# One scaling of the values moved to ScalarE, with reordered work at the start, in the last attention, in the experts' first steps and at the end

## The edit

VectorE writes only the cosine copy of the values; ScalarE writes the sine copy (`values_sine`), a job behind. The first three key blocks of the first front start with the product of the high halves, before the low half of x is there, and three warming products fewer stand ahead of them. In the last attention the first block table is read after sum 8 and the norm is applied after sum 13 (before: ahead of masking 6, after sum 12). In the experts' first steps the last turning comes behind two first layers, and the last norm, gate, ranks and table come one block later. At the end the planes are loaded and added one after the other, and the last store is split in two.

```diff
+SINE_AT = {_j + 1: _m for _j, _m in V_AT.items()}
-BUSY_ROWS, BUSY_SUMS, BUSY_HALVES = 9, 4, 6
+BUSY_ROWS, BUSY_SUMS, BUSY_HALVES = 9, 4, 3
-LATE_ROWS_AT = {1: ..., 2: ..., 5: ((NU - 1, 0), (NU - 1, 1)), 6: ((NU - 1, 2),), 7: ((NU - 1, 3),)}
+LATE_ROWS_AT = {1: ..., 2: ..., 6: ((NU - 1, 0), (NU - 1, 1)), 7: ((NU - 1, 2),), 8: ((NU - 1, 3),)}
@@ sync, end
-            for k in range(NS):
-                sp.dma_start(zin[:, 0, k * SC:(k + 1) * SC, :], zv[:, 0, k * SC:(k + 1) * SC, :]).then_inc(zin_in[k], 16)
-            for k in (1, 3):
-                sp.wait_ge(out_ok, k + 1)
-                sp.dma_start(ov[:, k * SC:(k + 1) * SC, :], acc[:, k * SC:(k + 1) * SC, :]).then_inc(stored, 16)
+            for a in range(2):
+                for k in (0, 2):
+                    sp.dma_start(zin[:, a, k * SC:(k + 1) * SC, :], zv[:, a, k * SC:(k + 1) * SC, :]
+                                 ).then_inc(zin_in[a][k], 16)
+            for first, last in ((SC, 2 * SC), (NC - SC, NC - 2)):
+                sp.wait_ge(out_ok, -(-last // SC))
+                sp.dma_start(ov[:, first:last, :], acc[:, first:last, :]).then_inc(stored, 16)
@@ scalar
+            def values_sine(i, m):
+                act.wait_ge(v_add, i * V_JOBS + m + 1)
+                act.activation(vcs[:, m // 2, (m % 2) * 8:(m % 2) * 8 + 8, 1, 0:DH],
+                               vb[:, m % 2, :].rearrange("p (h d) -> p h d", d=DH), ACT.Copy,
+                               scale=rot[:, 1, i * SC + m // 2:i * SC + m // 2 + 1]).then_inc(v_sin, 1)
 front:          act.activation(dst, ps[:, j % 4, :], ACT.Relu, bias=bcols[:, col:col + 1]).then_inc(big_ok, 1)
+                    if j in SINE_AT:
+                        values_sine(i, SINE_AT[j])
...
                 keys(i, 0)
+                values_sine(i, V_JOBS - 1)
@@ scalar, experts
             hidden(0)
-            turn_out(NS - 1, SC - 1)
             share(NS - 1)
             hidden(1)
+            turn_out(NS - 1, SC - 1)
             hidden(2)
+            hidden(3)
             y_turned(NS, 7)
-            hidden(3)
             hidden(4)
+            hidden(5)
             share(NS)
@@ scalar, end: as sync, for k in (1, 3), and stores (0, SC), (2 * SC, 3 * SC), (NC - 2, NC)
@@ vector, values
-                for s in range(2):
-                    last = dve.tensor_scalar(vcs[:, m // 2, ..., s, 0:DH], vb[:, m % 2, :]..., rot[:, s, ...], None, ALU.mult)
-                last.then_inc(v_rot, 1)
+                dve.tensor_scalar(vcs[:, m // 2, ..., 0, 0:DH], vb[:, m % 2, :]..., rot[:, 0, ...], None, ALU.mult).then_inc(v_rot, 1)
@@ vector, last attention
-                    if i == NS - 1 and p == 6:
-                        table(0)
-                        if i == NS - 1 and n == GROUPS - 4:
+                        if i == NS - 1 and n == 8:
+                            table(0)
+                        if i == NS - 1 and n == GROUPS - 3:
                             normed2(i)
@@ vector, end
+            def add_results(a, k):
+                dve.wait_ge(zin_in[a][k], 16)
+                if a == 1:
+                    dve.wait_ge(sum_ok, k + 1)
+                tile = acc[:, k * SC:(k + 1) * SC, :]
+                dve.tensor_tensor(tile, tile, zin[:, a, k * SC:(k + 1) * SC, :], ALU.add
+                                  ).then_inc(out_ok if a == 1 else sum_ok, 1)
@@ vector, experts: weighed(0) ahead of the last norm's stats; normed2, best_two, places,
   match_blocks and table of the last unit each one block later
@@ tensor
+            def first_blocks(count):
+                pe.wait_ge(xThi_ok, 1)
+                for b in range(count):
+                    mm(ps[:, b, :], w_hi[1][:, b * P:(b + 1) * P], xT_hi[:], start=True, stop=False)
+                pe.wait_ge(xTlo_ok, 1)
+                for b in range(count):
+                    mm(ps[:, b, :], w_hi[1][:, b * P:(b + 1) * P], xT_lo[:], start=False, stop=False)
+                    if b == 0:
+                        pe.wait_ge(wlo_ok, 1)
+                    mm(ps[:, b, :], w_lo[1][:, b * P:(b + 1) * P], xT_hi[:], start=False, stop=True).then_inc(big_ps, 1)
@@ tensor, experts
-            hidden(0)
+            first = pe.value_load(tab[0:1, 0, 0:1], min_val=0, max_val=E - 1)
             pe.wait_ge(tcs_ok, NS * GROUPS)
             pe.wait_ge(st_ok, NS * GROUPS)
             gate(NS - 1, 5)
-            turn_out(NS - 1, SC - 1)
+            hidden(0)
             block_rows(2)
             hidden(1)
+            turn_out(NS - 1, SC - 1)
+            down(0, first)
             project(NS - 1, SC - 1)
             ranks(NS - 1)
-            down(0)
             step(1)
+            step(2)
             pe.wait_ge(x2_ok, NS * SC)
             turn_y(NS, 7)
-            step(2)
-            gate(NS, 7)
             step(3)
+            gate(NS, 7)
             step(4)
-            ranks(NS, 7)
             step(5)
+            ranks(NS, 7)
+            step(6)
             pe.wait_ge(cnt_ok, NU)
             blocks_before(1, 6)
-            step(6)
             step(7)
-            block_table(1, 6)
             step(8)
-            step(9)
+            block_table(1, 6)
```

More of the change, by code:

```diff
@@ L87 @@
 RESULTS_AT = {3: (0, 1), 4: (2,), 8: (3, 4), 9: (5,), 10: (6, 7), 11: (8,), 12: (9, 10), 13: (11,), 14: (12, 13)}
-LATE_ROWS_AT = {1: ((NU - 2, 2),), 2: ((NU - 2, 3),), 5: ((NU - 1, 0), (NU - 1, 1)), 6: ((NU - 1, 2),), 7: ((NU - 1, 3),)}
+LATE_ROWS_AT = {1: ((NU - 2, 2),), 2: ((NU - 2, 3),), 6: ((NU - 1, 0), (NU - 1, 1)), 7: ((NU - 1, 2),), 8: ((NU - 1, 3),)}
 PACED = 14
@@ L228, in moe_block @@
         z_out = [sem(f"z_out{k}") for k in range(ZR)]
-        zin_in = [sem(f"zin_in{k}") for k in range(NS)]
+        zin_in = [[sem(f"zin_in{a}_{k}") for k in range(NS)] for a in range(2)]
         tri_in = sem("tri_in")
@@ L258, in moe_block @@
         v_rot = sem("v_rot")
+        v_sin = sem("v_sin")
         kn_ps = sem("kn_ps")
@@ L411, in _ @@
                 sp.wait_ge(z_out[k], 16 * len(range(k, NB, ZR)))
-            for k in range(NS):
-                sp.dma_start(zin[:, 0, k * SC:(k + 1) * SC, :], zv[:, 0, k * SC:(k + 1) * SC, :]).then_inc(zin_in[k], 16)
-            for k in (1, 3):
-                sp.wait_ge(out_ok, k + 1)
-                sp.dma_start(ov[:, k * SC:(k + 1) * SC, :], acc[:, k * SC:(k + 1) * SC, :]).then_inc(stored, 16)
-            sp.wait_ge(stored, 16 * NS)
+            for a in range(2):
[5 more added lines that the diff above has]
+                sp.dma_start(ov[:, first:last, :], acc[:, first:last, :]).then_inc(stored, 16)
+            sp.wait_ge(stored, 16 * (NS + 1))
         @block.gpsimd
@@ L605, in out_sums @@
                     act.wait_ge(v_rot, i * V_JOBS + V_JOBS)
+                    act.wait_ge(v_sin, i * V_JOBS + V_JOBS)
                 if n >= 2:
@@ L657, in _ @@
             hidden(0)
-            turn_out(NS - 1, SC - 1)
             share(NS - 1)
             hidden(1)
+            turn_out(NS - 1, SC - 1)
             hidden(2)
+            hidden(3)
             y_turned(NS, 7)
-            hidden(3)
             hidden(4)
+            hidden(5)
             share(NS)
-            for b in range(5, NB):
+            for b in range(6, NB):
                 hidden(b)
@@ L670, in _ @@
                 act.wait_ge(z_out[k], 16 * len(range(k, NB, ZR)))
[L671 to L675, removed]
+            for a in range(2):
+                for k in (1, 3):
+                    act.dma_start(zin[:, a, k * SC:(k + 1) * SC, :], zv[:, a, k * SC:(k + 1) * SC, :]
+                                  ).then_inc(zin_in[a][k], 16)
+            for first, last in ((0, SC), (2 * SC, 3 * SC), (NC - 2, NC)):
+                act.wait_ge(out_ok, -(-last // SC))
+                act.dma_start(ov[:, first:last, :], acc[:, first:last, :]).then_inc(stored, 16)
         @block.vector
@@ L717, in values @@
                     dve.wait_ge(v_rot, i * V_JOBS + m - 1)
+                    dve.wait_ge(v_sin, i * V_JOBS + m - 1)
                 dve.tensor_tensor(vb[:, m % 2, :], ps[:, 4, :], bv_all[:, (m % 2) * 512:(m % 2) * 512 + 512],
@@ L720, in values @@
                 dve.wait_ge(v_add, i * V_JOBS + m + 1)
-                for s in range(2):
-                    last = dve.tensor_scalar(vcs[:, m // 2, (m % 2) * 8:(m % 2) * 8 + 8, s, 0:DH],
-                                             vb[:, m % 2, :].rearrange("p (h d) -> p h d", d=DH),
-                                             rot[:, s, i * SC + m // 2:i * SC + m // 2 + 1], None, ALU.mult)
-                last.then_inc(v_rot, 1)
+                dve.tensor_scalar(vcs[:, m // 2, (m % 2) * 8:(m % 2) * 8 + 8, 0, 0:DH],
+                                  vb[:, m % 2, :].rearrange("p (h d) -> p h d", d=DH),
+                                  rot[:, 0, i * SC + m // 2:i * SC + m // 2 + 1], None, ALU.mult).then_inc(v_rot, 1)
             def front(i, tail):
@@ L1004, in weighed @@
                                   ).then_inc(z_ok, 1)
-            def add_results(k):
```

(67 more changed lines are left out.)

## The program it belongs to

```python
# attention, on layernorm(x)
Q, K = relu(x @ Wq + bq), relu(x @ Wk + bk);  V = x @ Wv + bv
angles = pi / (2 * 512) * arange(512)          # the kernel: one sequence of 2048
def step(carry, inp):                          # scan over positions
    S_cos, S_sin = S_cos + kc[:, None] * v, S_sin + ks[:, None] * v
    z_cos, z_sin = z_cos + kc, z_sin + ks
    num = qc @ S_cos + qs @ S_sin;  den = max(sum(qc * z_cos + qs * z_sin), 1e-6)
    return num / den
x = x + out.reshape(T, 1024) @ Wo + bo
# experts, on layernorm(x)
top_w, top_idx = top_k(xf @ gate_w, 2);  top_w = softmax(top_w)
h = gelu(xf @ w1[e] + b1[e]);  y = h @ w2[e] + b2[e]
x = x + sum over the two experts of top_w * y
```

## Baseline

| | |
|---|---|
| Median of three runs | 363.3 us (363.23 to 363.57) |
| Profiled execution: own time, span | 363.52 us, 361.7 us |
| Granted TensorE clock, mean | 0.983 of full speed |
| Busy: PE, PEld | 338.2 us (94%), 307.0 us (85%) |
| Busy: DVE, ACT, POOL | 232.5 (64%), 157.2 (43%), 130.1 us (36%) |
| Chain that ended last | PE 82%, DVE 9%, DMA 3%, issue 2% |

### One profiled run, no edit

One profiled execution on the slowest core, in us unless ns is written; L12 is line 12 of the kernel. 1 busy time (PEld: TensorE's weight loads), 2 busy tenths in 40 slices (PEclk: granted clock), 3 DMA queues, 4 the chain that ended last, 5 costly groups with the idle time before them and its releaser, 6 DMA issues.

```text
span 361.7 us, 11471 instructions
## 1 busy us (share of the span) xinstructions
PE 338.2 (94%) x4381; PEld 307.0 (85%) x4381; DVE 232.5 (64%) x742; ACT 157.2 (43%) x369; POOL 130.1 (36%) x130
## 2 busy tenths in 40 slices
PE   7999999999999999999999999999999999999910
PEld 7788999888899988889998878998889899999910
DVE  4778985478766547886654789756656555555416
ACT  4664442455244245534414553432345555655600
POOL 4000833210186321017732010645137676555430
PEclk9999999999999999999999999999999999999985
DMA  7953332430001000000100006100556677676128
GB/s 257 324 216 138 143 140 91 181 130 11 17 19 50 17 2 2 1 11 26 52 12 8 0 3 204 48 28 26 159 155 195 190 207 235 209 196 190 35 81 268
DMA packets 32773, 38.67 MB, mean 107 GB/s; under 512 B 4139, under 2 KB 25024, under 8 KB 31696
## 3 DMA queue, kind: packets, MB, share of 16 engines
q1 hardware_dynamic: 27248, 31.90, 28.0%
q0 software_dynamic: 2272, 4.46, 3.7%
q10 hardware_dynamic: 3200, 1.58, 1.5%
HBM read 22.91 MB, written 15.47 MB: 106 GB/s over the span
## 4 chain that ended last, share of the span: by engine, by line
PE 82%; DVE 9%; DMA 3%; issue 2%; POOL 1%; ACT 1%; ACTq 0%; DVEq 0%; POOLq 0%
PE ps L1176 9%; PE ps L1374 9%; PE ps L1128 9%; PE ps L1359 9%; PE ps L1218 8%; PE ps L1155 8%; PE ps L1183 7%; PE ps L1060 6%; PE ps L1062 6%; PE ps L1061 6%; DMA zin<-zbuf 2%; PE ps L1208 2%; PE ps L1137 2%; PE ps L1346 1%; DVE am L755 1%
## 5 line engine op out<-in xcount | busy, mean ns | idle before, releaser
L651 ACT ACTIVATE hT<-ps,b1t 128x128 f32<-128x128 f32 x156 | 44.5, 368 | 35.1 <-PE ps L1359 35.1
L441 POOL TENSOR_TENSOR on<-tcs,rden 128x1024 f32<-128x1024 f32 x16 | 30.4, 1903 | 81.0 <-DVE rden L778 81.0
L483 POOL DMA_INDIRECT ybuf<-yr,slot x32 | 31.8, 994 | 66.2 <-DVE yr L850 31.1
L608 ACT ACTIVATE os<-ps 128x260 f32<-128x260 f32 x64 | 24.8, 388 | 65.4 <-PE ps L1183 65.4
L765 DVE TENSOR_TENSOR state<-ps,state 128x260 f32<-128x260 f32 x64 | 27.4, 428 | 38.0 <-ACT os L608 35.9
L524 POOL DMA_INDIRECT zbuf<-z,tokens x39 | 38.4, 984 | 27.5 <-DVE z L1003 23.0
L1374 PE MATMUL ps<-w_sb,hT 128*128 x312 | 41.8, 277 | 0.6 <-DVE zs L999 0.4
L1176 PE MATMUL ps<-vcs,am 128*64 128x65 f32 x1024 | 42.2, 225 | 0.0
L1359 PE MATMUL ps<-xb,w1b 128*128 128x128 f32 x312 | 41.8, 277 | 0.1
L1176 PEld LDWEIGHTS ps<-vcs,am 128*64 128x64 f32 x1024 | 36.8, 137 | 3.9 <-issue 0.2
L755 DVE TENSOR_TENSOR am<-ps,pair 128x1024 f32<-128x1024 f32 x32 | 38.6, 1207 | 1.8 <-PE ps L1128 1.8
(11 more groups left out here) (120 smaller groups left out, 560.6 us busy)
## 6 DMA issues: line engine op xcount, KB each, us to landing
w1b<-in_L_ffn_w SPq DMA_DIRECT2D x39, 256.0 KB, 2.8
ybuf<-blank SPq DMA_DIRECT2D x8, 1152.0 KB, 4.9
yb<-ybuf SPq DMA_DIRECT2D x39, 72.0 KB, 2.4
w_sb<-in_L_ffn_w SPq DMA_DIRECT2D x8, 256.0 KB, 4.2
x_sb<-in_L_attn_x SPq DMA_DIRECT2D x4, 256.0 KB, 5.4
pair<-c_pair SPq DMA_DIRECT2D x16, 64.0 KB, 2.0
zin<-zbuf SPq DMA_DIRECT2D x4, 256.0 KB, 4.9
zin<-zbuf ACTq DMA_DIRECT2D x4, 256.0 KB, 5.6
```

What stands on the lines that cost most here:

```text
L441: pool.tensor_tensor(on[:, c % 2, :, :], tcs[:, c % 2, :, 0:DH], rden[:, c % 2, :, None].broadcast_to([P, H, DH]), ALU.mult).then_inc(on_o ...
L483: pool.indirect_dma_start(ybuf, bass.IndirectOffsetOnAxis(ap=slot[:, k, c:c + 1], axis=0), yr[:, k, c, :], None).then_inc(y_out[u], 16)
L651: act.activation(hT[:, b % 2, f, :], ps[:, b % 2 * 2 + f // 2, f % 2 * P:f % 2 * P + P], ACT.Gelu, bias=b1t[:, b % XR, f:f + 1]).then_inc( ...
```

## Timing with the edit

About level: a run takes 0.49% less time than it did.

| | before | after |
|---|---|---|
| Median of ten runs | 363.43 us (363.17 to 363.95) | 361.66 us (360.78 to 363.41) |
| Profiled execution: own time, span | 363.52, 361.7 us | 361.32, 359.5 us |

The ratio is 0.9951 with a 95% interval of 0.9939 to 0.9963: 1.8 us faster (1.3 to 2.2), where 2.6 us were forecast. The profiled pair differs by 2.2 us.

The account below looks back on a forecast made before the run. TensorE was taken to bound the kernel, its chain covering 82% of the span. Gains of 0.9 + 0.5 + 0.5 + 0.4 + 0.3 = 2.6 us gave 360.7 us, 8 times in 10 between 359.3 and 362.9 us.

Parts of the forecast that it names:

- The last turning behind two first layers: First expert steps: two first layers cover the turning's 0.7 us wait for GpSimd; 0.5 us net gain.
- The cost at the projection: First expert steps: the last turning's projection now follows ScalarE's second block of activations, leaving 0.5 us net of 0.7 us.
- The fronts: Second norm's rows: turning waits for VectorE three times, 1.1 us together; VectorE's relief removes most, 0.9 us gain.
- The norm applied behind both sums of the last attention: Last attention: between two sums the norm cost TensorE 0.5 us; behind both it costs nothing, 0.5 us gain.
- The start: First products: high half ready at 8.21 us, products began at 9.08 us; of 0.8 us, 0.4 us counted as gain.
- The bound that was named: Start: the fifth block needs the first bank emptied, which ScalarE does from 11.54 to about 12.2 us, unchanged.
- The end: Last sums: two adds remain after the last groups land; split store and fewer writes among reads may give 0.3 us.
- The loss that was feared: Four fronts: ScalarE's added scalings keep banks from TensorE, costing 5.5 us, ending about 366 us; slower given 0.10.

## Afterwards

### Why the prediction was right in direction and range, and too large in size

The time, 361.66 us, lies within the forecast 359.3 to 362.9 us, but the gain is 1.8 us and not 2.6. The main cause of the gain is the sine copy on ScalarE: VectorE, relieved of a copy of 0.49 us per value job, lets TensorE off its waits at the fronts. Alone it made the kernel 1.1 us faster (ratio 0.9969, from 0.9947 to 0.9991), and without it the rest of the change gave 0.6 us (0.9983, from 0.9963 to 1.0004, so not clear of nothing); in the traces TensorE's lead grows by 1.0 us in the fronts with it and by nothing without it.

- **The last turning behind two first layers: forecast 0.5 us, measured nothing.** This is the step that failed. The forecast was that two first layers put ahead of the last turning cover its 0.7 us wait for GpSimd, at a cost of 0.2 us at the projection behind it. That wait did end. But the order brought TensorE to the fourth block's rows while VectorE was still at the last norm's statistics and the ranks' places, which themselves wait for the projection; TensorE stood 0.8 us for them. With the old order of these steps the kernel took 362.0 us, 0.9945 of before: no slower. With the rows copied ahead of the statistics the wait was gone, 0.9 us came back there and 0.2 us were lost again at a later wait for VectorE; the time, 361.74 us or 0.9943 of before, can't show it. The cost at the projection was measured as forecast (0.2 us); what the forecast left out is what VectorE had queued behind it.
- **The fronts: forecast 0.9 us, measured 1.0, half by another wait, so the size is partly luck.** The forecast took most of the 1.1 us that weight loads waited, three times, for VectorE's rows of the second norm. Their end gave TensorE only 0.20, 0.16 and 0.16 us: the weight loads had waited up to 0.4 us each, but TensorE's own list of waits before has no line for these rows, so it still had products to run. The other 0.5 us came where the second scores wait for the first mask, 0.39 in the last front. The forecast did not price that.
- **The norm applied behind both sums of the last attention, where it had stood between them: forecast 0.5 us, gained only if a load is in time.** In the profile of the changed kernel 0.3 us of it is left when the gate's products start. In two other kernels with the same move TensorE instead waited 0.6 and 0.7 us for the load of the second block's rows.
- **The first table a sum earlier was not in the forecast and gave 0.48 us** by the trace, at the turning that is held until VectorE has read the table. With table and norm both put back the kernel took 362.4 us, a ratio of 0.9953 with an interval of 0.4%, so the time alone does not show it.
- **The start: forecast 0.4 us, measured about 0.3, from the landing of x.** The bound that was named, the emptying of the first bank on ScalarE, from 11.54 us and unchanged, is the right one, but its time is not fixed: in the changed kernel it began at 11.98 us, behind ScalarE's work on the query weights. In the five kernels with the new start the first scores came 14.4 to 14.6 us after ScalarE began on these weights, which was anywhere from 10.68 to 11.56 us.
- **The end: forecast 0.3 us, measured about 0.2** with a spread of 0.7; start and end together are 0.4 us by the ratios (0.9962 without them, 0.9951 with), within the intervals of both.
- **The loss that was feared, 5.5 us if ScalarE with its added scalings holds banks from TensorE in the four fronts, did not happen.** The forecast expected ScalarE to be busy for more than 10 of 12 us of a front; in the second front it was busy for 9.06, up from 7.26. With the sine copy alone, the first scores came 22.18 us after x, exactly as before, and TensorE gained in each later front.

The terms by the traces (0.3 at the start, 1.0 in the fronts, 0.5 at the table, 0.3 at the norm, -0.2 for the steps behind the gate, 0.2 at the end) make 2.1 us, with start and end as means over several kernels; the profiled pair differs by 2.2. The medians give 1.8. That the landings of the loads, which differ between executions (by 0.3 us for x, 1.0 us for the query weights), make up the rest is likely but not shown.

### What to carry to other kernels

On a kernel whose main engine is busy for 94%, count a helper's relief by the waits that it ends and not by the work that it sheds: 12 us less busy time on VectorE were worth 1.1 us. After moving work on the main engine's list, follow each helper's list a few steps on: here a wait that was taken away returned where the helper had something long queued ahead of what was wanted next. A table of leads by marked products, from one profile of each kernel, shows where a gain arises when runs with intervals of 0.25 to 0.4% can't part it; it can be read down to what stretches with equal lists differ by, here 0.3 us in most kernels and 0.9 in one.

### What the runs showed of the hardware

The same copy, 128x512 from SBUF to SBUF with a scale per partition, took 0.487 us on VectorE and 0.720 us on ScalarE in the changed kernel (median of 32 each), while what they read of that size from PSUM (bias and relu, bias addition) took 0.69 us on both. The Trainium skill, "ScalarE: Activation LUTs", section "What ACT_TABLE_LOAD costs", gives about 280 ns plus 0.833 ns an element for an activation with one operand per partition, by which a row of 512 would be an estimated 707 ns; the 720 ns of the trace agree within 2%. Moving the copy made it half as long again and still paid.

The landing of the same first loads differed between the profiled executions by as much as most terms of the change are worth: x, by when VectorE starts on it, between 3.41 and 3.70 us, and the query weights, by when ScalarE starts on them, between 10.57 and 11.56 us.
